# A group norm with windowed attention: TensorE's last part as a loop over own banks, the last attention tile on VectorE, 20 strips of statistics aggregated early

**Profile.** One profiled execution on the slowest core, in us unless ns is written; L12 is line 12 of the kernel. 1 busy time (PEld: TensorE's weight loads), 2 busy tenths in 40 slices (PEclk: granted clock), 3 DMA queues, 4 the chain that ended last, 5 costly groups with the idle time before them and its releaser, 6 DMA issues. The chain is left out here.

```text
span 658.7 us, 41713 instructions; the slowest of 8 cores (651.7 to 658.7 us)
## 1 busy us (share of the span) xinstructions
PE 586.1 (89%) x19086; PEld 504.9 (77%) x19086; DVE 529.9 (80%) x463; ACT 458.5 (70%) x642; POOL 540.1 (82%) x276
## 2 busy tenths in 40 slices
PE   0964088999999999999999999999999999999985
PEld 0653057888888888888888888888888888888863
DVE  1977856788888888888888888888888888888872
ACT  0000016888888888888888888888888888888861
POOL 8002003999999999999999999999999999999982
PEclk9976588999999999999999999999999999999996
DMA  8999900010222222222222222211111111111112
GB/s 246 329 328 327 336 19 1 0 49 35 91 89 86 91 98 98 98 99 98 98 98 98 98 98 98 98 49 49 49 49 49 49 49 49 49 49 49 49 51 100
DMA packets 12557, 64.87 MB, mean 98 GB/s; under 512 B 1392, under 2 KB 2288, under 8 KB 12528
## 3 DMA queue, kind: packets, MB, share of 16 engines
q1 hardware_dynamic: 12528, 64.56, 28.1%
HBM read 38.86 MB, written 25.69 MB: 98 GB/s over the span
## 5 line engine op out<-in xcount | busy, mean ns | idle before, releaser
L293 POOL TENSOR_TENSOR att<-expd,rden 128x1568 f32<-128x1568 f32 x64 | 226.4, 3538 | 0.0
L646 DVE TENSOR_REDUCE smax<-ps_scores 128x392 f32<-128x1568 f32 x64 | 114.7, 1792 | 70.2 <-PE ps_scores L477 70.2
L662 DVE RECIPROCAL rden<-den 128x392 f32<-128x392 f32 x64 | 166.0, 2594 | 3.1 <-POOL den L286 2.9
L259 POOL TENSOR_TENSOR xn_low<-pixels,xn_high 128x784 fp32r<-128x784 f32 x64 | 119.8, 1872 | 41.8 <-ACT xn_high L313 41.8
L279 POOL TENSOR_TENSOR half<-expd 128x784 f32<-128x784 f32 x64 | 119.6, 1869 | 19.9 <-ACT expd L379 14.2
L477 PE MATMUL ps_scores<-queries,keys 32*64 32x49 f32 x8448 | 103.0, 231 | 21.3 <-issue 9.0
L477 PEld LDWEIGHTS ps_scores<-queries,keys 32*64 32x64 f32 x8448 | 96.3, 132 | 29.4 <-issue 29.4
L498 PE MATMUL ps_out<-att_out,w_proj 128*128 128x392 f32 x278 | 116.6, 505 | 2.0 <-PEq L502 2.0
L653 DVE TENSOR_TENSOR expd<-smax,ps_scores 128x1568 f32<-128x1568 f32 x64 | 114.4, 1787 | 2.2
L490 PEld LDWEIGHTS ps_out<-att,values 49*32 49x32 f32 x8448 | 82.8, 106 | 26.6 <-issue 26.6
L490 PE MATMUL ps_out<-att,values 49*32 49x49 f32 x8448 | 91.9, 214 | 7.7 <-issue 4.0
(11 more groups left out here) (64 smaller groups left out, 780.0 us busy)
## 6 DMA issues: line engine op xcount, KB each, us to landing
pixels<-x SPq DMA_DIRECT2D x47, 784.0 KB, 19.0
out<-pixels SPq DMA_DIRECT2D x31, 784.0 KB, 4.0
pixels<-x SPq DMA_DIRECT2D x4, 196.0 KB, 21.6
out<-pixels SPq DMA_DIRECT2D x2, 392.0 KB, 2.6
w_qkv<-w_qkv_t SPq DMA_DIRECT2D x1, 192.0 KB, 8.2
w_proj<-w_proj_t SPq DMA_DIRECT2D x1, 64.0 KB, 8.2
group<-group_mean SPq DMA_DIRECT2D x1, 64.0 KB, 8.6
```

Source lines behind the costliest of these rows:

```text
L259: pool.tensor_tensor(xn_low[:, u % RING, :], unit_pixels(u), plain(xn_high[:, u % RING, :]), ALU.subtract).then_inc(s_low, 1)
L293: pool.tensor_tensor(att[:, u % RING, :, :], expd[:, u % EXPS, :, :], rden[:, u % 2, :].unsqueeze(1).broadcast_to([P, NH, PN]), ALU.mult). ...
L646: dve.tensor_reduce(smax[:, :], ps_s[:, :, 0:PN].rearrange("p h n -> p n h"), AX.X, ALU.max).then_inc(s_max, 1)
L662: dve.reciprocal(rden[:, u % 2, :], den[:, u % 2, :]).then_inc(s_r, 1)
```

**Timings so far.**

| | before |
|---|---|
| time, median of 3 runs (lowest) | 659.64 us (658.64) |
| the profiled execution's own time | 660.58 us |
| its span on the slowest core (core 4) | 658.7 us |
| spans of the 8 cores | 651.7 to 658.7 us |
| busy: TensorE, VectorE, GpSimd, ScalarE | 89%, 80%, 82%, 70% |
| mean granted TensorE clock, core 4 | 0.960 |

**Computes.**

```python
# x: (8, 128, 224, 224) f32; windows of 7x7 pixels (N = 49), 4 heads of 32 channels
v = group_norm(x, G=32)            # mean and variance over 4 channels and all pixels
qkv = einsum('bcxy,oc->boxy', windows(v), w_qkv)
q, k, v = split(qkv)               # per window: (49, 4, 32) each
scores = einsum('bnhd,bmhd->bnmh', q, k) * scale
attn = softmax(scores, axis=-1)    # axis -1 is the axis of the 4 heads
out = einsum('bnmh,bmhd->bnhd', attn, v)
return x + einsum('bchw,oc->bohw', out, w_proj)
```

**Patch.** The early aggregation covers 20 strips in place of 26, and VectorE no longer waits for GpSimd's fills before it counts. One warm-up matmul ahead of the mean is left out. For the last four units (60 to 63) attend writes to own banks, two of the four banks of the scores each, and the projections of 60 and 62 write there too; those of 61 and 63 stay in `ps_out`. TensorE's straight code becomes a loop of two rounds, each for one pair of units, with the last values' projections in its first round. ScalarE and GpSimd have a written order of the last stages, VectorE normalises the attention tile of unit 63, and the last four units are stored as eight transfers of 392 pixels.

```diff
@@ -41,10 +41,10 @@
     EXPS = 4
     assert NUNIT * UTOK == PIXELS and STRIPS * STRIP == PIXELS and STRIPS == 2 * SLOTS
 
-    EARLY = 26
+    EARLY = 20
     EARLY_SHARE, LATE_SHARE = EARLY / STRIPS, (STRIPS - EARLY) / STRIPS
 
-    WARM_COUNT, WARM_MEAN, WARM_COEF = 8, 2, 2
+    WARM_COUNT, WARM_MEAN, WARM_COEF = 8, 1, 2
     LATE_STEPS = 4
     BETWEEN, VAR, DEV, GROUP_STEPS = 2, 3, 4, 6
     COEF_STEPS = 2
...
@@ -129,6 +130,8 @@
         s_wh = sem("weights_high_ready")
         s_bias_ps = sem("bias_in_psum")
         s_bias = sem("bias_copied")
+        s_last = sem("odd_late_attention_ready")
+        s_tail = sem("late_octet_residual_added")
         s_xh = sem("unit_high_ready")
         s_k_ps = sem("octet_k_in_psum")
...
-        def steps(stages):
+
+
+        def attended_banks(u):
+            return ps_o if u < TAIL else ps_s[:, 2:4, :] if u % 2 else ps_s[:, 0:2, :]
+
+        def projected_banks(u):
+            return ps_s[:, 0:2, :] if u >= TAIL and u % 2 == 0 else ps_o
+
+        def steps(stages, end=NUNIT):
...
@@ -216,25 +227,26 @@
                 sp.dma_start(octet_pixels(g), x[:, g * TOK:(g + 1) * TOK]).then_inc(s_piece[o], 16)
             sp.wait_ge(s_bn, STRIPS - 4).then_inc(s_warm, 1)
             sp.wait_ge(s_bn, STRIPS).then_inc(s_warm, 1)
-            for s in range(STRIPS - 1):
-
-                sp.wait_ge(s_o_ps, LEAD + (s + 1) * UPS + 1)
+            for s in range(STRIPS - UPS):
+                if (s + 1) * UPS < TAIL:
+
+                    sp.wait_ge(s_o_ps, LEAD + (s + 1) * UPS + 1)
+                else:
+                    sp.wait_ge(s_tail, 2)
                 sp.dma_start(out[:, s * STRIP:(s + 1) * STRIP],
                              pixels[:, s % SLOTS, :]).then_inc(s_st[s % SLOTS], 16)
                 if 0 < s <= SLOTS:
 
                     sp.wait_ge(s_st[s - 1], 16)
                     load(s - 1 + SLOTS)
-            for u in range(NUNIT - UPS, NUNIT):
-
-                sp.wait_ge(s_o_ps, LEAD + min(u + 2, NUNIT))
-                if u == NUNIT - 1:
-
-                    sp.wait_ge(s_res, 2)
-                sp.dma_start(out[:, u * UTOK:(u + 1) * UTOK],
-                             unit_pixels(u)).then_inc(s_st[SLOTS - 1], 16)
+            for u in range(TAIL, NUNIT):
+                for o in range(2):
+
+                    sp.wait_ge(s_tail, 2 * (u - TAIL + 1) + o + 1)
+                    sp.dma_start(out[:, (2 * u + o) * TOK:(2 * u + o + 1) * TOK],
+                                 octet_pixels(2 * u + o)).then_inc(s_st[u // UPS % SLOTS], 16)
             for slot in range(SLOTS):
-                sp.wait_ge(s_st[slot], 16 * (1 + (UPS if slot == SLOTS - 1 else 1)))
+                sp.wait_ge(s_st[slot], 16 * (1 + (2 * UPS if slot >= TAIL // UPS % SLOTS else 1)))
 
         @block.gpsimd
...
@@ -292,13 +304,19 @@
                 pool.wait_ge(s_o_ps, LEAD + u - RING + 1)
                 pool.tensor_tensor(att[:, u % RING, :, :], expd[:, u % EXPS, :, :],
                                    rden[:, u % 2, :].unsqueeze(1).broadcast_to([P, NH, PN]),
-                                   ALU.mult).then_inc(s_att, 1)
+                                   ALU.mult).then_inc(s_last if u == TAIL + 1 else s_att, 1)
 
             def next_low_part(u):
                 if u >= RING:
                     low_part(u)
 
             steps([(sum_halves, -2), (sum_heads, -2), (next_low_part, 1), (normalise_attention, -3)])
+            normalise_attention(NUNIT - 3)
+            sum_halves(NUNIT - 2)
+            sum_heads(NUNIT - 2)
+            sum_halves(NUNIT - 1)
+            sum_heads(NUNIT - 1)
+            normalise_attention(NUNIT - 2)
 
         @block.scalar
...
@@ -383,12 +401,32 @@
 
                 act.wait_ge(s_p[1], LEAD_P[1] + u - 1)
                 act.activation(att_out[:, u % 2, :, :, :].rearrange("p a j n -> p j a n"),
-                               ps_o[:, :, 0:PN].rearrange("p j (a n) -> p j a n", n=N),
+                               attended_banks(u)[:, :, 0:PN].rearrange("p j (a n) -> p j a n", n=N),
                                ACT.Copy).then_inc(s_o, 1)
 
             steps([(copy_first_k, 0), (copy_first_q, 0), (copy_second_q, 0), (copy_second_k, 0),
                    (normalise, -2), (next_high_part, 2), (copy_attended, -4), (exp, -1),
-                   (copy_first_v, -2), (copy_second_v, -2)])
+                   (copy_first_v, -2), (copy_second_v, -2)], NUNIT - 1)
+            copy_first_k(NUNIT - 1)
+            copy_first_q(NUNIT - 1)
+            copy_second_q(NUNIT - 1)
+            copy_second_k(NUNIT - 1)
+            normalise(NUNIT - 3)
+            copy_attended(NUNIT - 5)
+            exp(NUNIT - 2)
+            copy_first_v(NUNIT - 3)
+            normalise(NUNIT - 2)
+            copy_second_v(NUNIT - 3)
+            exp(NUNIT - 1)
+            copy_attended(NUNIT - 4)
+            normalise(NUNIT - 1)
+            copy_first_v(NUNIT - 2)
+            copy_second_v(NUNIT - 2)
+            copy_attended(NUNIT - 3)
+            copy_first_v(NUNIT - 1)
+            copy_second_v(NUNIT - 1)
+            copy_attended(NUNIT - 2)
+            copy_attended(NUNIT - 1)
 
         @block.tensor
...
@@ -479,23 +516,26 @@
                                            queries[rows, u % RING, t:t + N], start=True, stop=True)
                 mm.then_inc(s_s, 1)
 
-            def attend(u):
-
-                pe.wait_ge(s_att, 1).then_inc(s_att, -1)
-                pe.wait_ge(s_res, 2).then_inc(s_res, -2)
+            def attend_in(u, banks):
                 for a in range(PAIRS):
                     for j in range(2):
                         rows = slice(j * HALF, j * HALF + N)
                         for h in range(NH):
-                            mm = pe.matmul(ps_o[h * HD:(h + 1) * HD, j, a * N:(a + 1) * N],
+                            mm = pe.matmul(banks[h * HD:(h + 1) * HD, j, a * N:(a + 1) * N],
                                            values[rows, u % RING, a, h * HD:(h + 1) * HD],
                                            att[rows, u % RING, h, a * N:(a + 1) * N],
                                            start=True, stop=True)
                 mm.then_inc(s_o_ps, 1)
 
-            def project(u, o):
+            def attend(u):
+
+                pe.wait_ge(s_att, 1).then_inc(s_att, -1)
+                pe.wait_ge(s_res, 2).then_inc(s_res, -2)
+                attend_in(u, ps_o)
+
+            def project(u, o, banks=ps_o):
                 tokens = att_out[:, u % RING, :, :, :].rearrange("p a j n -> p (a j n)")
-                pe.matmul(ps_o[:, o, 0:TOK], w_proj[:, :], tokens[:, o * TOK:(o + 1) * TOK],
+                pe.matmul(banks[:, o, 0:TOK], w_proj[:, :], tokens[:, o * TOK:(o + 1) * TOK],
                           start=True, stop=True).then_inc(s_p[o], 1)
 
             def project_first(u):
@@ -554,32 +594,40 @@
                     step(turn, 0)
                     step(turn, 1)
 
-
-            project_second(NUNIT - 5)
-            attend(NUNIT - 4)
-            values_copied()
-            first_v(NUNIT - 2)
-            second_v(NUNIT - 2)
-            project_first(NUNIT - 4)
-            project_second(NUNIT - 4)
-            attend(NUNIT - 3)
-            values_copied()
-            first_v(NUNIT - 1)
-            second_v(NUNIT - 1)
-            project_first(NUNIT - 3)
-            project_second(NUNIT - 3)
-            attend(NUNIT - 2)
-            project_first(NUNIT - 2)
-            project_second(NUNIT - 2)
-            values_copied()
-            attend(NUNIT - 1)
-            project_first(NUNIT - 1)
-            project_second(NUNIT - 1)
+            def project_late(u):
+                pe.wait_ge(s_o, 1).then_inc(s_o, -1)
+                project(u, 0, projected_banks(u))
+                project(u, 1, projected_banks(u))
+
+
+
+
+            project_second(TAIL - 1)
+            with pe.Fori(0, 2) as late:
+                pe.wait_ge(s_att, 1).then_inc(s_att, -1)
+                pe.wait_ge(s_free, 1).then_inc(s_free, -1)
+                attend_in(TAIL, attended_banks(TAIL))
+                with pe.If(late < 1):
+                    copied(s_v_copied[0])
+                    first_v(NUNIT - 2)
+                    copied(s_v_copied[1])
+                    second_v(NUNIT - 2)
+                pe.wait_ge(s_last, 1).then_inc(s_last, -1)
+                attend_in(TAIL + 1, attended_banks(TAIL + 1))
+                project_late(TAIL)
+                with pe.If(late < 1):
+                    copied(s_v_copied[0])
+                    first_v(NUNIT - 1)
+                    copied(s_v_copied[1])
+                    second_v(NUNIT - 1)
+                pe.wait_ge(s_res, 2).then_inc(s_res, -2)
+                project_late(TAIL + 1)
+                with pe.If(late < 1):
+                    copied(s_v_copied[0])
+                    copied(s_v_copied[1])
 
         @block.vector
         def _(dve):
-            dve.wait_ge(s_pad, PADS)
-
```

(42 more changed lines are left out.)

**Estimate beforehand.** Behind the last scores a chain, not an engine's total work, was taken to bound the kernel; 659.6 - 7.5 (tail) - 1.7 (statistics) = 650.4 us, 1.4% less, between 647.0 and 655.0.

**Effect.** The kernel now needs 1.1% less time.

The changed kernel takes 651.95 us (median of 4 runs, 651.47 to 652.32) against 659.64 us (median of 3 runs, 658.64 to 660.15) for the kernel before in the same comparison: a ratio of 0.9885, 95% interval 0.9866 to 0.9905, that is 1.1% less. Executions in which one die ran disturbed lie far above these numbers (729.04 us for one of before) and are left out of all medians and ratios here.

The account below looks back on a forecast made before the run.

Parts of the forecast that it names:

- The size of the tail: Stretch behind the last scores: predicted to give 7.5 us.
- The attend of the last unit, 63: Tail, TensorE: with own banks it waits only for TensorE's earlier work and starts near 643.5 us, 6 us earlier.
- What follows it: Tail behind attend 63: stays about as long, gaining 1 to 2 us if the clock holds up.
- the attention tile of unit 63 come 4 us earlier: Tail: attention 63 was estimated ready near 642 us, 4 us earlier.
- the earlier exponential: Tail, ScalarE: the last exponential starts right behind its subtraction, about 3 us earlier.
- VectorE's faster product: Tail: VectorE does the last normalisation; it took 1.79 us for a same-sized subtraction, GpSimd 3.5 for this normalisation.
- The statistics: Part before the first scores: predicted to give 1.7 us net.
- The catching up of VectorE: Statistics: with the early aggregation six strips earlier VectorE catches up with the loads, worth about 2.3 us.
- The longer late aggregation: Statistics: the late aggregation of 12 strips costs some 0.6 us more.
- a lower clock in the first units: Strongest counter-case, with the tail's clock and TensorE's instruction waits: all gain lost, 661 us; no chance of its own.
- The wait for the fills: Start of the kernel: made up for long before, so leaving it out gives nothing.
- The loop's second round: Strongest counter-case, with fewer warm-up matmuls: TensorE waits for instructions at lower clock, 661 us; no chance of its own.

**Why the prediction was right, and in which steps it was wrong.**

**The main cause.** The kernel got faster because the last attends no longer wait for residuals in PSUM. Before, attend and output projection of every unit used the same two banks, so each of the last four attends had to wait until the unit before it had been attended, copied, projected and added. Such a turn took 5.6 us with two values' projections in it; the last one, without them, took 4.7 us at the full clock and 5.7 to 6.0 where the clock had fallen, whatever was ready. With the new order of ScalarE's and GpSimd's stages alone the last tile was ready 5.4 us before TensorE could use it, and the kernel took 658.38 us for 659.46, no difference that can be told. With own banks but the order of before it took 652.39 us for 659.97, and with the new tail alone, statistics undone, 651.44 for 659.46. Behind the last scores' maximum the slowest core needed 30.86 us before and 22.94 after.

**The size of the tail** was forecast as 7.5 us, and the slowest core gained 7.9. The attend of the last unit, 63, was said to start 6 us earlier; reckoned from the last maximum it came 5.9 earlier. What follows it was said to shorten by 1 to 2 us with a clock that holds; it went from 9.3 us (649.42 to 658.7) to 7.2 (643.27 to 650.5), at a granted clock of 1.00 where it had been 0.50. Part of the gain is therefore the clock: the tails of before were 28.1 us on three cores that kept it to the end, and up to 31.0 on cores that lost it, and those of after 22.5 to 23.4 on all. So the new tail gives some 5 us on any core, and nearly 3 more on the slowest, where it also keeps the clock. Half a microsecond of the 5 is neither banks nor clock, and the prediction had no term for it: the span ends 2.9 to 3.0 us behind the last residual on the cores of before and 2.4 to 2.6 us behind it after, where the last store carries 392 pixels in place of 784. No run put the old stores back, so that this is the store's size is likely but not shown.

**What the tail's gain was put down to** was right about the banks and gave the tiles too large a part. The prediction let the attention tile of unit 63 come 4 us earlier, through the earlier exponential, GpSimd's order and VectorE's faster product, took away the bank's wait, and had the last attend wait for TensorE's own work. All of it happened: the exponential started 3.2 us earlier and the tile was ready 3.9 us earlier, both reckoned from the last maximum. But the tile was not what the last attend had been waiting for: before, it was ready at 646.15 us and used at 649.42. The new order alone brought nothing that could be measured. With own banks and the old order the last attend started 16.2 us behind the last maximum on every core, for 15.7 on the slowest core with the whole change and 21.6 before; and with the last tile back on GpSimd under own banks the kernel took 651.49 us (ratio 0.9881 to the kernel before, for 0.9885). Two chains ran side by side here, and shortening the tiles' chain counted only after the banks' chain was cut, and then for some tenths of a microsecond.

**The statistics** were forecast to bring 1.7 us. This step failed. One term of it was mis-sized and one was missing. The catching up of VectorE was put at 2.3 us, and the late aggregation started 0.9 us earlier (median of the cores, 87.50 to 86.63). The fall of the loads' rate at 83 to 84 us was taken for the point that VectorE could be held to; but a strip takes it 1.9 us to count, and even with nothing in its way it had three strips left at 82.34 us on the slowest core and counted them for 5.75 us without a pause. The longer late aggregation cost 0.65 us (1.46 for 0.81), as forecast. Missing from the sum was the clock. With VectorE in step with the loads, the warm-up matmuls that are tied to its counts end early, there is one less ahead of the mean, and TensorE was busy for 3.16 of the 6 us from 84 to 90 (core 0), for 5.71 before. The granted clock then fell to 0.50, and the first scores' maximum came 13.41 us behind the late aggregation for 11.25. The new statistics alone gave a ratio of 0.9988 (0.9971 to 1.0005), nothing that can be told from no change, with the first scores' maximum 0.4 us later than before. The prediction had named a lower clock in the first units, as a way to lose all of the gain; it came, and with more warm-up matmuls, which kept the clock at 1.00, the 13.41 us fell to 11.58. Between the slowest cores of before and after the loss of 1.7 us was made good by another stretch: on three cores of before the clock fell to 0.72 to 0.77 from 104 to 110 us, for 1.4 to 2.1 us of time, and on none after.

**The wait for the fills** was said to be worth nothing, as VectorE had caught up long before. The trace of before agrees: VectorE waits there for a strip at 59 us. The wait was not taken out alone.

**The loop's second round** was feared to wait for instructions. TensorE is idle for 0.32 us in front of attend 62, the first of that round, and its weight loads for 0.21 us in front of attend 63. The longer pause stands in the first round: on six of the 8 cores TensorE stops for 0.46 to 0.82 us within the attend of unit 61, and the profile shows nothing that it waits for. The two cores without that stop have the shortest tails, 22.5 and 22.7 us for 23.0 to 23.4. Straight code with own banks was not run, so what the loop itself gives or costs stays open. The forecast time of 650.4 us lies about 1.5 us under the measured one, close to the 1.7 us that the statistics did not bring.

**What to carry to other kernels.**

Behind the last producer of a pipeline, look for the resource that each unit holds from its first step to its last, here two PSUM banks, and read its period from the starts of the same instruction in successive units. Distances that don't change when the inputs come earlier (5.6 to 5.7 us here, with a tile lying ready for 5.4) say that the resource sets the pace; in a drain, banks that the finished stages have left free are the place to go.

Warm-up work that is tied to another engine's progress ends earlier when that engine gets faster. When such an engine is sped up, size the filler again by the granted clock behind it.

**What the runs showed of the hardware.**

The granted clock fell without any long pause of TensorE. In the changed kernel's statistics, on core 0, its longest pause between 84 and 90 us was 1.40 us; it was busy for 3.16 us of the six, and the clock was 0.50 from 90 to 95 us. With the two larger warm-up counts it was busy for 5.06 of the six, and the clock stayed at 1.00. On core 5 of the changed kernel the sparse stretch came later, 0.56 us busy of the two from 89 to 91, and so did the fall, behind 92 us. The clock came back while the projections of the first units ran (0.50 in the stretch to 98 us and 0.70 behind it on core 5). The Trainium skill, page "TensorE: Matmul & The Clock Gate", section "What's actually happening", says that the lower clock is the default and that activity lifts it; the two stretches of core 0 agree, with 0.50 behind the sparser one and 1.00 behind the busier one.

The cores of one kernel can differ by 3 us in their tails with the clock: the tails of before were 28.1 us on three cores and 30.9 and 31.0 on two others, with a clock from 638 to 655 us of 0.94 to 0.98 on the fast ones and of 0.75 and 0.67 on the slow ones. On core 4, at the lower clock, the last attend took 1.80 us and its four projections 2.95; on core 5, at the full clock, they took 1.37 and 1.55. The metric takes the slowest core, so a change that keeps the clock on all of them gains more than its median core shows: 5.65 us on the median span (654.50 to 648.85), 8.2 on the largest.
